# First mixture of experts: units taken in pairs on TensorE, with the first products four units ahead

## The diff under test

`LEAD` goes from 3 to 4. TensorE's loop takes two first products at every even step and two second products at every odd step, where it took one of each at every step. All other steps (turn, latent, logits, turn_rows, output) stay at their step numbers, between the two. ScalarE's and VectorE's loops keep their form; as they are placed by `LEAD`, they rectify and square one unit further on at each step than before, and everything else they do stands one unit later in their order.

```diff
-    FB, R, CR, LEAD = 3, 4, 6, 3
+    FB, R, CR, LEAD = 3, 4, 6, 4
...
             for u in range(-LEAD, UNITS0):
-                if u + LEAD < UNITS0:
+                if u + LEAD < UNITS0 and u % 2 == 0:
                     first(u + LEAD)
+                    first(u + LEAD + 1)
                 if u == 0:
                     turn_rows(0)
...
-                if u >= 0:
+                if u >= 0 and u % 2:
+                    second(u - 1)
                     second(u)
```

## What the kernel has to compute

```python
logits = jnp.einsum('th,eh->te', x, gate_w)          # 32 experts
scores = jax.nn.sigmoid(logits)
sb = scores + gate_bias
# two of four groups by the sum of their two best, then the best 8 experts
wsel = wsel / wsel.sum(-1, keepdims=True) * 2.5
cw = zeros((T, E)).at[rows, topi].add(wsel)
x_lat = x @ fc1_w.T                                  # 256 -> 128
h = relu2(jnp.einsum('tl,eil->eti', x_lat, w1))      # each expert 128 -> 128
h = h * cw.T[:, :, None]
y_lat = jnp.einsum('eti,eli->tl', h, w2)             # summed over the experts
routed = y_lat @ fc2_w.T                             # 128 -> 256
shared = relu2(x @ shared_up_w.T) @ shared_down_w.T  # inner width 512
out = shared + routed
```

## Baseline

| | |
|---|---|
| time, median of 3 runs | 2749.17 us (2742.75 to 2754.91) |
| profiled execution, time / span | 2749.97 us / 2748.2 us |
| PE busy | 2522.3 us (92%) |
| DVE busy | 1902.9 us (69%) |
| ACT busy | 1481.6 us (54%) |
| POOL busy | 1002.0 us (36%) |
| mean granted clock of TensorE | 0.944 |
| 1500 to 1720 us: PE busy by stretches of 20 us | 17.73, 20.00, 19.67, 17.52, 20.00, 20.00, 18.21, 19.28, 20.00, 20.00, 18.74 us |

### Its profile

One profiled execution on the slowest core, in us unless ns is written; L12 is line 12 of the kernel. 1 busy time (PEld: TensorE's weight loads), 2 busy tenths in 40 slices (PEclk: granted clock), 3 DMA queues, 4 the chain that ended last, 5 costly groups with the idle time before them and its releaser, 6 DMA issues. The chain is left out here.

```text
span 2748.2 us, 56377 instructions
## 1 busy us (share of the span) xinstructions
PE 2522.3 (92%) x19976; PEld 1564.1 (57%) x19976; DVE 1902.9 (69%) x3690; ACT 1481.6 (54%) x2662; POOL 1002.0 (36%) x987
## 2 busy tenths in 40 slices
PE   6899999999999999999977999769988987999999
PEld 5577677776777767777753444522222224566665
DVE  4777867678776777767867664458777874765544
ACT  3466756666666666666764443314646565533322
POOL 1255645456454554545655667300001002420000
PEclk9999999999999999999988999757879898999999
DMA  3000000000000000000016446210000000432221
GB/s 107 1 11 8 12 8 11 2 8 12 7 11 2 7 12 7 11 3 7 11 58 129 127 127 136 82 46 1 23 2 24 1 1 30 139 105 67 62 66 50
DMA packets 51891, 105.64 MB, mean 38 GB/s; under 512 B 9288, under 2 KB 13512, under 8 KB 51592
## 3 DMA queue, kind: packets, MB, share of 16 engines
q1 hardware_dynamic: 50376, 100.96, 12.8%
q0 software_dynamic: 1216, 0.79, 0.1%
HBM read 94.84 MB, written 6.68 MB: 37 GB/s over the span
## 5 line engine op out<-in xcount | busy, mean ns | idle before, releaser
L539 POOL TENSOR_TENSOR a_p_lo<-a_p,a_p_hi 128x512 f16<-128x512 f32 (+3 forms) x640 | 650.3, 1023 | 657.5 <-ACT a_p_hi L693 655.0
L768 DVE TENSOR_TENSOR a_s<-a_ps_s,a_neg_rows 128x512 f32<-128x512 f32 (+3 forms) x640 | 387.1, 606 | 148.8 <-PE a_ps_s L613 99.0
L692 ACT ACTIVATE a_p<-a_s 128x512 f32<-128x512 f32 (+3 forms) x640 | 359.9, 562 | 210.2 <-DVE a_s L768 209.4
L1715 DVE TENSOR_REDUCE a_partial<-a_ps_m 128x1 f32<-128x512 f32 (+3 forms) x640 | 349.0, 604 | 104.0 <-PE a_ps_m L1639 61.9
L626 PE MATMUL a_ps_z<-a_v_hi,a_p_hi 128*128 128x129 f16 x2176 | 398.7, 221 | 3.4 <-DVE a_zn L778 3.4
L628 PE MATMUL a_ps_z<-a_v_hi,a_p_lo 128*128 128x129 f16 x2176 | 397.4, 220 | 0.0
L627 PE MATMUL a_ps_z<-a_v_lo,a_p_hi 128*128 128x128 f16 x2176 | 396.8, 219 | 0.0
L1696 ACT ACTIVATE a_p<-a_ps_s 128x1024 f32<-128x1024 f32 (+3 forms) x320 | 268.2, 894 | 221.8 <-PE a_ps_s L1666 220.6
L742 DVE TENSOR_REDUCE a_partial<-a_ps_aux 128x1 f32<-128x512 f32 (+3 forms) x640 | 361.2, 601 | 0.0
L693 ACT ACTIVATE a_p_hi<-a_s 128x512 f16<-128x512 f32 (+3 forms) x640 | 354.0, 553 | 0.0
L626 PEld LDWEIGHTS a_ps_z<-a_v_hi,a_p_hi 128*128 128x128 f16 x2176 | 212.5, 98 | 52.7 <-issue 17.5
(11 more groups left out here) (345 smaller groups left out, 5598.2 us busy)
## 6 DMA issues: line engine op xcount, KB each, us to landing
f_cw<-cw SPq DMA_DIRECT2D x160, 256.0 KB, 3.8
w_stage<-in_f_chunks SPq DMA_DIRECT2D x25, 384.0 KB, 3.4
wa_stage_odd<-in_w_odd SPq DMA_DIRECT2D x10, 640.0 KB, 3.9
f_experts<-in_f_experts SPq DMA_DIRECT2D x8, 512.0 KB, 9.8
f_cw<-cw SPq DMA_DIRECT2D x16, 224.0 KB, 3.0
wa_stage_even<-in_w_even SPq DMA_DIRECT2D x9, 384.0 KB, 3.0
set_wmod<-in_wmod SPq DMA_DIRECT2D x2, 1536.0 KB, 9.2
f_cw<-cw SPq DMA_DIRECT2D x16, 192.0 KB, 2.7
```

Source lines behind the costliest of these rows:

```text
L539: nc.gpsimd.tensor_tensor(p_lo[:, u % PR, c:QB], p32[:, u % EB, c:QB], p_hi[:, u % PR, c:QB], ALU.subtract).then_inc(p_lo_ready, 1)
L692: nc.scalar.activation(p32[:, u % EB, c:QB], s32[:, u % SR, c:QB], ACT.Exp, scale=scale)
L768: nc.vector.tensor_tensor(s32[:, u % SR, c:QB], ps_s[:, u % SB, c:QB], neg_rows[:, h % 2, qb * QB + c:(qb + 1) * QB], ALU.add).then_inc(s_ ...
L1715: nc.vector.tensor_reduce(partial[:, h % 2, h // 2, qt % TPB, kb:kb + 1], ps_m[:, place[step] % AB, 0:max_keys1(qt, kb)], AX_X, ALU.max).t ...
```

## Timing with the edit

Slower: a run takes 0.56% more time than it did.

The changed kernel takes 2766.52 us (median of 8 runs, 2759.23 to 2772.61), beside 2751.14 us (median of 8) for the kernel before: a ratio of 1.0056, 95% interval 1.004 to 1.0072. It is slower by 15 us, outside the range forecast (2743 to 2759).

What follows compares the result with a forecast made beforehand. TensorE was taken to set the pace in the first mixture, so only waiting could move: minus 4 us removed, plus 5.6 us added, net plus 1.6 us of 2749.17; predicted 2751 us, range 2743 to 2759.

Steps and rivals of the forecast that it cites:

- most of what is saved returns as this wait: I count 2 us of the 6.3 saved: TensorE in the first mixture: 6.3 us of waits for GpSimd go, bank waits return during routing, 2 us net saved.
- The start of the stage: First mixture's start, 3.7 us of waiting for VectorE: one first product slips in ahead, 1.3 us saved.
- The two turns side by side: Steps 10 and 11: adjacent turns share a bank, second waits for ScalarE's eviction, 1.2 us in three blocks, plus 3.6 us.
- After the last second product of a block: Four short first products follow at once, ScalarE's eviction of y in the way: 0.7 us in three blocks, plus 2 us.
- The 0.7 us to be saved by the last units: End of the first mixture: the last units were to save 0.7 us of waiting.
- The steady state: TensorE, 1.50 us per expert, products back to back: pairing saves nothing on switching between half-precision and fp32 products.
- The forecast's other side: Chain from first product to VectorE's result exceeds 3.0 us in most pairs: 0.3 us each, 2771 us; slower 0.06.

## Looking back

### Why the prediction was wrong

The forecast was no change, 2751 us; measured were 2766.5 us beside 2751.1 us.

**The main cause.** The first mixture, from its first transposition (turn) to its last second product, grew from 284.4 to 300.0 us. 11.0 of these 15.6 us were lost in the stretch of a block in which the next block of tokens is prepared (steps 10 to 23 of 36, in three blocks). There VectorE sets the time, not TensorE: from the first turn to the routing weights it squares units and routes by turns, and the last 15.5 us of this chain run without one wait in both kernels. The pairs hurt twice. They lengthen the stretch of the second block from 26.6 to 28.0 us, since the logits come behind two second and two first products, ScalarE waits for them before it rectifies the next unit, and VectorE's wait for ScalarE there grows from 0.49 to 2.00 us. And they take one first and one second product, 1.5 us, out of the work that TensorE does beside the chain. That is 2.9 us in the second block, 4.8 and 3.3 us in the first and third. With single units in steps 8 to 23 of these blocks, and pairs everywhere else, the stretch took 26.60 us again, the mixture 287.7 us instead of 300.0 us, and the kernel 2752.9 us beside 2749.2 us. That kernel undoes both harms together. Of the first alone there is one trace: with the logits one step earlier on TensorE the wait fell to 1.28 us and the stretch to 27.3 us, but the kernel still took 2766.8 us. The second is counted from the order of the products and was not tried alone.

**The step that failed: "most of what is saved returns as this wait: I count 2 us of the 6.3 saved".** The forecast took away TensorE's 6.3 us of waiting for GpSimd's product, and let 4.3 us of them return as waits for a bank, since with three banks the later first product of a pair waits for VectorE's result of three units before. The 6.3 us went, and the wait was named rightly. Its size was wrong: it went from 3.9 us (5.1 us with that of a shared unit) to 21.3 us, some 16 us more where 4.3 us were forecast. The slip was to take VectorE's time in the routing as given and to ask only how much slack TensorE has before it. The pairs also change what VectorE itself waits for, and VectorE's pace is the one that counts there. That the wait is one for a bank matters less: with the lead of four units and no pairs it was already 11.7 us, and the time was that of before. All of TensorE's waits together were 21.2 us before, 23.5 us with the lead alone and 32.9 us with the pairs. With a fourth bank the waits for a bank fell to 8.6 us, the wait for the routing weights rose from 3.8 to 15.0 us, and the kernel still took 2759.5 us, 10.4 us above the kernel before.

**The start of the stage.** One first product was to slip in ahead and save 1.3 us. Instead the first preparation began 2.0 us late. The first products of units 4 and 5 now come before the first routing rows are turned; the second of them waits 2.14 us for VectorE, the rows are turned at 1458.51 instead of 1457.01 us, and the next first product waits 4.39 us instead of 3.70 us. This part comes with the lead and not with the pairs: with the lead alone the first preparation began 3.7 us later, of which one more first product done by then is 0.65 us.

**The two turns side by side.** Forecast 1.2 us in three blocks, measured 0.96 us each, 2.9 us in all: right in kind and nearly in size. It lies within the 11.0 us.

**After the last second product of a block.** 2 us were forecast for ScalarE's eviction of y. What the blocks lose between their preparations, and behind the last one, is 1.3, 0.1 and 1.2 us. In the first and the third of these pieces TensorE ran for a while at half rate (granted clock 0.97 over 43.8 us and 0.98 over 79.1 us, by estimate 1.3 and 1.6 us of clock), in the second the clock was 1.00, as in all of them before. So where the clock did not fall, the eviction cost at most 0.1 us. The 0.7 us to be saved by the last units are not seen.

**The steady state.** Nothing to save by fewer switches between half-precision and fp32 products: right. A pair takes 3.01 us, two single units took 2 x 1.506 us: in each unit 0.65 us of half-precision products and 0.86 us of the fp32 one, from start to start. The Trainium skill, TensorE: Matmul & The Clock Gate, section "Wait — 56ns, not 53.3ns?", gives 215.7 ns from start to start for 512 columns at the full clock. By that the trace agrees for the three half-precision products; the fp32 product takes four times as long in the trace.

**The forecast's other side.** It said that slower would come by 0.3 us in each of 72 pairs. In the steady pairs there is nothing; the loss comes in three stretches, some 3 to 5 us in each. Slower, which had a chance of 0.06, is what came, but not by this mechanism.

**The clock took a share.** Some of TensorE's waits were followed by half-rate stretches that the kernel before doesn't have. Stretches of the kernel after (busy times of PE, PEld, DVE, ACT and POOL, then the granted clock):

```profile
1480.00:1500.00 20.00, 15.88 (x71) 7.11 (x71) 11.71 (x37) 9.32 (x17) 10.25 (x8) 0.91 0.88 147
1500.00:1520.00 20.00, 15.14 (x48) 6.53 (x49) 15.68 (x32) 6.28 (x11) 13.08 (x10) 0.91 0.34 96
...
1640.00:1660.00 20.00, 15.48 (x48) 6.43 (x47) 16.16 (x44) 5.84 (x11) 12.02 (x10) 0.91 0.31 91
```

Before, the granted clock is 1.00 in all three. It fell from 2.4 to 1.2 GHz after TensorE had waited 2.43 us for VectorE at 1487.02 us, and again after it had waited 2.14 us at 1510.64 us. 0.09 of 20 us are 1.8 us, three times, 5.4 us; and at the start of the stage, 1444 to 1472 us, the granted clock, summed over stretches of 4 us, is 1.0 us of full clock less than before. So by estimate at most 6.4 of the 15.6 us passed through the clock. The cause stands without it: the second preparation lost 2.9 us and the third 3.3 us at a clock of 1.00 (the third fall comes as the stretch ends), while of the 4.8 us of the first (0.93 over 32.8 us) up to 2.3 us can be the clock's. Nor did every fall need the pairs: with the lead alone TensorE waited 2.00 us at the same place in the first preparation and the clock fell there too, while before it waited 1.99 us and the clock stayed. What the loss would be at a full clock wasn't tried.

**What was ruled out.** The lead of four units alone took 2749.0 us beside 2749.1 us for the kernel before (its mixture is 3.7 us longer in the one trace, and the interval of the time leaves room for up to 3.6 us). Six instead of four buffers for GpSimd's products took its waits for TensorE from 34.5 to 1.1 us and left the kernel at 2765.4 us.

### What to carry to other kernels

When a loop is reordered on the engine that is busiest on average, look for the stretches in which another engine paces it: there the order matters by what it puts ahead of that engine's chain and what it leaves to run beside it, and a change that is free everywhere else can cost several us each time. A wait for a buffer is settled by asking whether its releaser ever waits: VectorE never did in the last 15.5 us of its chain, so one more buffer mostly moved TensorE's wait to the next point, as 21.3 + 3.8 us became 8.6 + 15.0 us. A single row of a list of waits is a poor measure of a loss, and the sum over the engine a better one: TensorE's waits for a bank more than doubled, from 5.1 to 11.7 us, with the lead alone at no measured cost. And the longest new line in a list of waits (GpSimd's 34.5 us) can be worth nothing.

### What the runs showed of the hardware that was not expected

A fourth PSUM bank for the products in flight took 2.4 us off the mixture of the paired kernel, and made that of the kernel before, whose routing had to share a bank for it, 5.8 us longer (its time, 2753.8 beside 2749.1 us, does not show that clearly). The Trainium skill, Perfetto Trace Analysis, section "Matmul Optimizations", advises to use all eight PSUM banks. All these kernels do, and here it mattered more who holds the bank than how many rotate.

The waits of about 2 us were followed by a fall of the granted clock to 1.2 GHz in some places (0.66 from 1488 to 1492 us, 0.67 from 1512 to 1516 us) and not in others: in the kernel before, a wait of 1.99 us at 1483.98 us left it at 1.00. Three waits of 1.00 to 1.49 us, about 4.5 us apart, left it at 1.00 in the second block and were followed by a fall in the third.

That VectorE never waits does not mean that it works at one speed. In its chain, operations of the same shape differ up to fourfold, in both kernels; the kernel after:

```profile
1573.19 0.28 DVE L1246 TENSOR_TENSOR f_biased<-f_biased,f_chosen_g 128x128 f32<-128x128 f32 x1
...
1573.34 1.27 POOL L961 TENSOR_TENSOR f_prod<-f_scaled,f_cw 128x512 f32<-128x512 f32 x1 [1.23 <-DVE f_scaled L1289]
...
1573.51 1.24 DVE L1248 TENSOR_TENSOR f_biased<-f_biased,f_penalty 128x128 f32<-128x128 f32 x1
```

The long one begins while GpSimd multiplies a unit and ends 0.14 us after it, and so do the other long ones of this chain (1.13 us at 1575.77, 1.31 us at 1580.14) within 0.2 us of the end of a product. No run takes GpSimd's product away, so that it holds VectorE up is argued from the times alone. If it does, GpSimd's work is a part of the chain that sets the pace.
